# Attention in two passes: the first pass as one list of pieces over all groups, and each group's maxima turned late

## What was changed

The pieces of all groups become one list. The prologue does the first 53 of it (39 of group 0, 14 of group 1) where it did 78. Every group of the loop then does the 39 that follow, as far as there are any, so group 14 does the last 25 and group 15 none; before, groups 14 and 15 did none. The maxima of group `gi + 1` are turned at place 33 (block 8) of group `gi` and not at place 3.

```diff
+FIRST = NI + 3 * NI // 8
+MAX_AT = -(-4 * NB * (2 * NI - FIRST) // NI) + 2
+
+
 def ring(gi):
...
     for n in range(NB):
         for x in range(4):
             at = 4 * n + x
-            if gi + 2 < TG:
-                uses += [("item", i, n, x) for i in range(NI * at // (4 * NB), NI * (at + 1) // (4 * NB))]
-            if at == 3 and gi + 1 < TG:
+            begin = FIRST + NI * gi
+            uses += [("item", i, n, x) for i in range(begin + NI * at // (4 * NB), begin + NI * (at + 1) // (4 * NB)) if i < TG * NI]
+            if at == MAX_AT and gi + 1 < TG:
                 uses.append(("max", 0, n, x))
...
-BEGIN = [2 * NI + 1]
+BEGIN = [FIRST + 1]
...
-            for n in range(NI):
+            for n in range(FIRST - NI):
                 first_pass(1, n, NI + 1 + n)
...
-                        first_pass(gi + 2, i, use)
+                        first_pass(i // NI, i % NI, use)
...
-            for n in range(NI):
+            for n in range(FIRST - NI):
                 item(1, n, NI + 1 + n)
...
-                                item(gi + 2, i, use)
+                                item(i // NI, i % NI, use)
```

## The computation

```python
scores = jnp.einsum('bhqk,bhsk->bhqs', q, k) / jnp.sqrt(jnp.float32(dk))
scores = jnp.where(causal_mask, jnp.float32(-1000000000.0), scores)
weights = jax.nn.softmax(scores, axis=-1)
ctx = jnp.einsum('bhqs,bhsk->bhqk', weights, v)
return concat @ Wo + bo
```

## Baseline

| what | value |
|---|---|
| median of three runs | 1854.43 us (1852.64 to 1858.45) |
| the profiled execution's own time, and its span | 1858.6 us, 1856.4 us |
| all 624 reductions of the first pass (VectorE) | 371.4 us |
| all 384 exps of the second pass (ScalarE) | 295.2 us |
| group 3, from one load of heads (1150.51 us) to the next (1180.13 us) | 29.6 us |
| group 6, likewise (1256.77 us to 1298.03 us) | 41.3 us |
| VectorE split of the maxima into parts (L1811 to L1817), landing of a store of maxima (median) | about 1.1 us, 1.8 us |

### One profiled run, no edit

One profiled execution on the slowest core, in us unless ns is written; L12 is line 12 of the kernel. 1 busy time (PEld: TensorE's weight loads), 2 busy tenths in 40 slices (PEclk: granted clock), 3 DMA queues, 4 the chain that ended last, 5 costly groups with the idle time before them and its releaser, 6 DMA issues. The chain is left out here.

```text
span 1856.4 us, 25807 instructions
## 1 busy us (share of the span) xinstructions
PE 1344.3 (72%) x7178; PEld 725.3 (39%) x7237; DVE 1312.4 (71%) x2628; ACT 883.4 (48%) x1585; POOL 854.4 (46%) x933
## 2 busy tenths in 40 slices
PE   5947776777777868999253799988997998612637
PEld 2313332333333357889231234433442443202634
DVE  7999999999997442143754888888889887251315
ACT  5845555555554624565132066654663666401320
POOL 1667776677764027344651022122632641754750
PEclk9969999999999969999676799998998999855859
DMA  1000000000003425778324221100210103031315
GB/s 50 0 1 0 1 1 0 1 0 0 1 1 136 172 78 170 207 209 221 81 57 127 111 84 41 42 28 36 82 38 30 52 25 93 10 50 49 99 55 205
DMA packets 112245, 122.75 MB, mean 66 GB/s; under 512 B 28274, under 2 KB 87903, under 8 KB 108312
## 3 DMA queue, kind: packets, MB, share of 16 engines
q1 hardware_dynamic: 90616, 99.87, 17.4%
q0 software_dynamic: 10240, 15.79, 2.8%
q10 hardware_dynamic: 11264, 5.60, 1.0%
HBM read 76.68 MB, written 50.52 MB: 69 GB/s over the span
## 5 line engine op out<-in xcount | busy, mean ns | idle before, releaser
L1774 ACT ACTIVATE t_PT<-t_ps_s 128x1024 f32<-128x1024 f32 (+3 forms) x384 | 295.2, 812 | 268.5 <-PE t_ps_s L2062 268.0
L1798 DVE TENSOR_REDUCE t_negm<-t_ps 128x1 f32<-128x512 f32 (+4 forms) x624 | 371.4, 642 | 68.2 <-PE t_ps L2046 38.8
L435 POOL TENSOR_TENSOR s_HC<-s_H,s_C_sb 128x512 f32<-128x512 f32 x256 | 323.4, 1285 | 147.7 <-DVE s_H L523 123.5
L2043 PE MATMUL t_ps<-heads 128*128 128x512 bf16 (+3 forms) x720 | 221.6, 345 | 60.3 <-DVE t_negm L1798 38.1
L554 PE MATMUL ps_y<-s_HC,ident 128*128 128x512 f32 x512 | 252.9, 618 | 1.3 <-POOL s_HC L435 1.2
L1713 POOL TENSOR_SCALAR_AFFINE_SELECT t_PT<-t_PT 128x512 f32<-128x512 f32 x128 | 83.4, 654 | 334.0 <-ACT t_PT L1774 333.4
L473 ACT ACTIVATE s_dA<-m_DT,s_A 128x512 f32 (+1 forms) x256 | 170.2, 712 | 92.5 <-DVE s_H L523 92.3
L2062 PE MATMUL t_ps_s<-heads 128*128 128x512 bf16 (+3 forms) x760 | 183.8, 336 | 11.1 <-DMA heads<-max_parts 4.8
L540 PE MATMUL ps_b<-m_G,s_sel 128*128 (+1 forms) x128 | 75.2, 588 | 145.4 <-DVE s_H L523 124.6
L2077 PE MATMUL t_ps_c<-t_PT,t_VG 128*32 128x512 f32 (+3 forms) x1536 | 172.5, 523 | 6.9 <-POOL t_PT L1713 6.3
L2043 PEld LDWEIGHTS t_ps<-heads 128*128 128x128 bf16 x768 | 74.4, 100 | 230.7 <-DVE t_negm L1798 170.3
(11 more groups left out here) (319 smaller groups left out, 2503.5 us busy)
## 6 DMA issues: line engine op xcount, KB each, us to landing
f_w<-in_W_dram SPq DMA_DIRECT2D x93, 256.0 KB, 4.3
heads<-qk_parts SPq DMA_DIRECT2D x96, 192.0 KB
token_expert_rows<-k_zero SPq DMA_DIRECT2D x8, 1024.0 KB, 10.3
y_Y<-token_expert_rows SPq DMA_DIRECT2D x8, 1024.0 KB, 13.0
qk_parts<-p_parts SPq DMA_DIRECT2D x48, 128.0 KB, 2.4
f_XS<-expert_rows SPq DMA_DIRECT2D x19, 256.0 KB, 3.6
expert_rows_out<-f_YB ACTq DMA_DIRECT2D x19, 256.0 KB
slots<-X SPq DMA_DIRECT2D x8, 560.0 KB, 5.8
```

The lines of the kernel that those rows point to most:

```text
L435: nc.gpsimd.tensor_tensor(HC[:, g % RING, c, :], H[:, k, c, :], C_sb[:, k, :], ALU.mult).then_inc(s_hc, 1)
L1774: nc.scalar.activation(PT[:, n % RP, 2 * p:2 * p + 2, 0:wd], src, ACT.Exp, scale=DK ** -0.5).then_inc(s_exp, 1)
L1798: nc.vector.tensor_reduce(out, ps_1[use % BANKS1][:, 0:h * width].rearrange("p (h k) -> p h k", h=h), AX.X, ALU.max, negate=True).then_inc ...
L2043: mm = nc.tensor.matmul(out[:, u * width:(u + 1) * width], Q[g][:, j + u, qt * P:(qt + 1) * P], K[g][:, j + u, c * CH:c * CH + width], sta ...
```

## On the chip

New time over old: 1.0054, so slower.

The changed kernel takes 1863.7 us in the median of 10 runs (1861.1 to 1868.4), the kernel before 1854.25 us in 10 runs of the same series; the ratio is 1.0054, with a 95% interval of 1.0042 to 1.0066. The profiled execution took 1867.0 us (span 1864.8 us), that of before 1858.6 us (span 1856.4 us).

What follows compares the result with a forecast made beforehand. TensorE was taken to bound plain groups, VectorE groups with routing, a transfer the stretch ahead of the loop. 1854.4 + 1 (clock at start) + 3 (late turn) + 2 (group 14) gave about 1860 us, range 1849 to 1873.

Steps and rivals of the forecast that it cites:

- The prologue gives nothing: Ahead of the loop: 14.1 us of VectorE work leave, but first scores wait for the maxima's load behind head loads; no gain.
- The allowance of 1 us for a lower clock at the start: Loop start: TensorE, idle some 15 us, may begin at a lower clock; 0 to 3 us lost, 1 in the sum.
- The late turn stalls nine groups, 3 us in all: Plain groups: maxima turned at block 8 arrive barely in time; 0 to 1.5 us stall each, 3 us in all.
- the sum of 8.6 to 9 us from the turn to the landed load: Late turn: 1.5 us emptying banks, 2 parts, 1.2 issue, 1.8 landing, 2.1 load, against about 9 us available.
- In the loop each group keeps 39 pieces: Loop groups: the number of pieces per group stays 39; no cost was given for their order.
- Group 14 costs 2 us: Group 14: 25 added pieces make about 32 us against 29.9 us today, filling GpSimd's and ScalarE's waits; net 2 us more.
- the prediction's way to a faster kernel: Late turn free; group 14's routing between pieces, GpSimd's indices some 8 us sooner, pieces in idle time: 1848 us; faster 0.15.
- group 6 less 14 reductions, about 32 us: Group 14's length with 25 pieces: group 6's 41.3 us less 14 reductions of 0.65 us each.

## Review

### Why the prediction was right in its total and wrong in two of its steps

The main cause of the slowdown is the order of the pieces, which the prediction did not consider. Starting the loop with the 15th piece of a group shifts all 39 kinds of piece against the blocks and against the routing steps. Rotating the list by 14 pieces in the kernel before, and nothing else, took 1862.5 us for 1853.4 us (ratio 1.0053, 1.0040 to 1.0066); rotating it back in the changed kernel took 1852.9 us, where the change has 1863.7 us. That the order costs this much is shown both ways; by what path it does is known in part only. Point by point:

- **The prologue gives nothing: right.** The prediction said that 14 us of VectorE work leave the prologue but not the path, because the maxima's store stands behind the head loads in the queue. From the first piece to the first scores it was 51.24 us before and 51.28 us after. With the store put ahead of the loads of two groups this stretch fell to 31.7 us, and the changed kernel to 1853.8 us. The allowance of 1 us for a lower clock at the start wasn't needed. The Trainium skill, "DMA: Bandwidth & Descriptors", section "Queues, rings and completion order", says that each DMA engine consumes the descriptors of a ring in order. The traces agree: a store of 24 KB took 24.2 us behind the loads, and 2.3 us with the loads of two groups taken from ahead of it.
- **The late turn stalls nine groups, 3 us in all: wrong, also in sign.** The step that failed is the sum of 8.6 to 9 us from the turn to the landed load against about 9 us available. In the changed trace the same sum is 7.2 us, counted as in the prediction from the exp of block 8: 1.0 us until VectorE gets to the maxima (1.5 forecast), 1.8 for the parts (2), 1.25 to issue (1.2), 1.05 to land (1.8), 2.1 for the load. The next group's exp began 10.8 us after that of block 8, so nothing stalled. And the turn, which the prediction had as a loss or at best as free, is a gain: with the late turn alone the kernel took 1849.2 us, 4.2 us less than before (ratio 0.9983, 0.9973 to 0.9993). In the traces groups 6 and 10 took 39.8 and 40.1 us for 41.3 and 42.5, groups 5 and 9 42.4 and 43.1 us for 43.7 each. In groups 5, 9 and 13 the split of the maxima no longer stands beside the normalising: block 4 comes 3.1 to 3.2 us sooner, and 1.5 to 1.7 us of that go again beside the choice of experts. Why groups 6 and 10 gain was not tested.
- **"In the loop each group keeps 39 pieces": true, and the step that missed the main cause.** Equal numbers were taken for equal cost. In the two traces groups 0 to 13 rose from 490.2 to 497.9 us; with the late turn alone they took 485.8 us, with the rotation alone 500.1 us, with the change and the pieces put back 488.4 us. The cost does not sit in one place. With the rotation alone about half of it is in the five plain groups, 30.6 us each for 29.6, with a granted clock of 1.00, and only 0.3 us each in groups 5 and 9. In the changed kernel, set against the same kernel with its pieces put back, it is mostly in groups 5, 9 and 13, where VectorE normalises rows beside the first pieces: pieces of 512 columns now stand there in place of narrower ones, VectorE is full, and TensorE, which shares the banks in order, was busy 2.79 us of 5 us instead of 3.79 us. In the next 5 us its granted clock averaged 0.66, between its levels of 1.2 and 2.4 GHz, instead of 1.00. The clock is no fixed part of this: the kernel before shows 2.77 us and then 0.66 in the same stretch, and in another execution with the same wide pieces 2.95 us were followed by 1.00. At a full clock the wide pieces brought block 4 of group 5 at 14.3 us instead of 13.3 us, and with the lower clock at 15.6 us. With narrow pieces put back in the first twelve places of the changed kernel, groups 5 and 9 took 43.4 and 43.3 us for 45.8 and 46.0 us, but the kernel 1859.8 us, some 4 of the 10 to 11 us that all pieces put back gave. What the rest is made of stays open. The Trainium skill, "TensorE: Matmul & The Clock Gate", Part 1, describes the low clock as the default that activity releases. The traces agree in that the lower clock followed emptier stretches, and show that it did not follow each of them.
- **Group 14 costs 2 us: the pieces fill idle time, but the size is wrong.** GpSimd's wait for the routing's indices fell from 16.3 to 5.8 us, and its scatter started 7.1 us sooner in the group, close to the 8 us of the prediction's way to a faster kernel; even so the group grew by 6.3 us (33.28 to 39.55 us), of which group 15 gave back 1.1 us. Without 24 of its 25 pieces it took 32.97 us. The term that was mis-sized is "group 6 less 14 reductions, about 32 us". From its first exp to that of the next group, as the prediction counted its 29.9 us, group 14 took 37.3 us with 25 pieces and group 6 40.7 us with 39: the missing 14, at the light end of the group, saved 3.4 us and not the 9 us of their reductions. The other 25 stand beside VectorE's routing steps, and the exp of block 5 came 22.6 us after the group's first, for 9.2 us before.
- **The sum.** Forecast: +1 for the prologue, +3 for the turn, +2 for group 14, 1860 us. Measured step by step: the late turn alone takes the kernel from 1853.4 to 1849.2 us; the shorter prologue and the pieces of group 14, with the pieces at their old places, to 1852.9 us; the shift of the pieces to 1863.7 us, measured where the kernel before had 1854.3 us. That the total fell in the range and the direction held is luck in part: 10 to 11 us for the order were missed, and the turn gained 4 us where a loss of 3 us was forecast.

### What to carry to other kernels

When work is moved between stages, look not only at how much each stage then holds but at which pieces stand beside which: where two engines shared three banks in a fixed order, wide pieces beside a busy VectorE held the next blocks back by about 1 us a group at a full clock. Before crediting a shorter prologue, follow the chain that releases the loop; here it was a store of 24 KB behind loads of 192 KB, and only with that order changed did the shorter prologue show. Split a combined change: the late turn was a gain of 4 us that the shift of the pieces hid. And set a suspect stretch of the new trace against the old one too: the low clock early in group 5 of the change stands in the same stretch of the kernel before, so it does not explain the difference between the two.

### What the runs showed of the hardware

A permutation of equal work, the same pieces in another order, moved the whole kernel by 0.5%. TensorE's granted clock did not follow from its busy time alone. In group 5 of the change it did 20 matmuls in 5 us (2.79 us busy) and the mean granted clock of the next 5 us was 0.66. In group 9 of the kernel with the maxima's store first it also did 20 matmuls in 2.79 us, and the next 5 us had 1.00 (columns: window, its length, busy us and number of instructions of TensorE, its weight loads, VectorE, ScalarE and GpSimd, TensorE's granted clock, share of the DMA engines, GB/s):

```profile
1352.43:1357.43 5.00, 2.79 (x20) 1.05 (x19) 4.96 (x13) 3.05 (x5) 3.26 (x4) 1.00 0.24 98
1357.43:1362.43 5.00, 4.58 (x31) 1.53 (x31) 4.99 (x9) 1.77 (x4) 3.85 (x11) 1.00 0.20 82
```

With 39 matmuls (3.79 us busy) it was 1.00 too. The same code varies in these groups: group 5 took 45.8 us in one execution, with a mean granted clock of 0.85, and 44.5 us in another, with 0.94, so a difference of 1 us in one of them is read from more than one trace.
